# Softmax exponentials taken bank by bank instead of two banks at a time, with the work order refitted

## The edit

Each chunk gets its own exponential instruction, over one bank, and the two chunks of a pair may lie in any two free banks; before, one instruction read two neighbouring banks. Each exponential waits for the scores of its own chunk only and gives its bank back by itself. TensorE still writes the scores of two chunks in a row. The planner's durations for the exponentials and its weights for durations change with that, and all the constants from which `make_order` computes due times have new values, so that the order of the instructions on every engine is another one. The diff, with the tables of constants cut:

```diff
@@ -270,59 +270,59 @@
...
 AFTER = {
-    0: {"load": 1.499, "stats": 4.424, "ln": 4.629, "ctx": 0.522},
-    1: {"ctx": 1.295, "gate": 6.12, "project": 2.355, "stats": 5.23, "ln": 1.274},
...
+    0: {"load": 3.2022, "stats": 0.748, "ln": 1.0684, "ctx": 0.0},
+    1: {"ctx": 1.2363, "gate": 3.0693, "project": 1.6758, "stats": 4.4569, "ln": 1.0273},
...
 }
 PACE = {
-    0: 8.043, 1: 28.0, 6: 6.711, 7: 24.852, 3: 6.44, 4: 21.0, 9: 6.0, 10: 21.008
+    0: 8.0, 1: 28.0, 6: 6.8016, 7: 26.0, 3: 6.0, 4: 21.0, 9: 7.5379, 10: 20.0122
 }
 STOP = {
-    1: 3.0, 7: 3.03, 4: 4.696, 10: 4.51
+    1: 3.0, 7: 3.0, 4: 3.5, 10: 3.4361
 }
 LEAD = {
...
 COST = {
-    1: {"op": 0.0018, "max": 1.0, "val": 1.78},
-    7: {"op": 0.0018, "max": 1.0, "val": 1.84},
-    4: {"spread": 0.662, "max": 0.393},
-    10: {"spread": 0.553, "max": 0.87},
+    1: {"op": 0.0018, "max": 1.0, "val": 1.2},
+    7: {"op": 0.0018, "max": 1.0, "val": 1.2099},
+    4: {"spread": 0.39748, "max": 1.178},
+    10: {"spread": 0.38986, "max": 1.0524},
 }
...
 GAP = {
-    0: 12.023, 1: 16.108, 6: 21.417, 7: 3.838, 3: 11.251, 4: 9.221, 9: 14.797, 10: 10.574
+    0: 1.8866, 1: 12.0862, 6: 2.5203, 7: 11.421, 3: 13.8912, 4: 32.8257, 9: 16.4101, 10: 12.3563
 }
 SCORES_GAP = {
-    0: 18.817, 1: 4.396, 6: -7.451, 7: -30.774, 3: -10.111, 4: -15.468, 9: 7.155, 10: 8.561
+    0: 12.4841, 1: 6.4592, 6: 6.7933, 7: 2.4208, 3: 6.5224, 4: 4.8771, 9: 8.3979, 10: 10.3516
 }
 VALUES_AT = {
-    0: 0.562, 1: 0.6, 6: 0.837, 7: 0.6, 3: 0.621, 4: 0.6, 9: 0.61, 10: 0.597
+    0: 0.7639, 1: 1.0009, 6: 0.5997, 7: 0.6, 3: 0.5737, 4: 0.0129, 9: 0.6, 10: 0.0993
 }
-EXPAND, PROJECT = 10.034, -2.468
+EXPAND, PROJECT = 7.7527, 4.964
...
@@ -775,39 +775,38 @@
         un, c = CHUNKS[g]
         t, n = un.t, un.n
         tiles = len(t.tiles(c // t.heads))
-        if g % 2:
-            return
-        deps = []
-        if c == 0:
-            deps.append(("ACT", ("job", n, t.shift_job)))
-            if t.wide:
-                deps.append(("DVE", ("job", n, t.last_low)))
-        self.part("PE", "scores", due, one, (0.45 if t.wide else 0.12) * tiles, deps, 0.25)
-        deps = [("PE", ("scores", g))]
+        if g % 2 == 0:
+            deps = []
+            if c == 0:
+                deps.append(("ACT", ("job", n, t.shift_job)))
+                if t.wide:
+                    deps.append(("DVE", ("job", n, t.last_low)))
+            self.part("PE", "scores", due, one, (0.45 if t.wide else 0.12) * tiles, deps, 0.25)
+        deps = [("PE", ("scores", g - g % 2))]
         if g >= PROBS:
             deps += self.chunk_parts(g - PROBS)
-        self.part("ACT", "exp", due, one, 0.96 if tiles == 2 else 0.6, deps)
+        self.part("ACT", "exp", due, one, 0.58 if tiles == 2 else 0.38, deps)
 
     def values(self, due, one):
         _, n, pair = one
         un = UNITS[n]
         t = un.t
-        deps = exps = [("ACT", ("scores", un.chunk + c)) for c in t.chunks_of(pair)[::2]]
+        deps = [("ACT", ("scores", un.chunk + c)) for c in t.chunks_of(pair)]
         if pair == 0:
             if t.wide:
-                deps = deps + [("ACT", ("job", n, t.last_val))]
+                deps.append(("ACT", ("job", n, t.last_val)))
             elif un.p == 0:
-                deps = deps + [("ACT", ("pre", t.sub, un.u, m)) for m in of_kind(t.sub, "val")]
+                deps += [("ACT", ("pre", t.sub, un.u, m)) for m in of_kind(t.sub, "val")]
             if n:
-                deps = deps + [("ACT", ("close", n - 1))]
+                deps.append(("ACT", ("close", n - 1)))
         tiles = len(t.tiles(pair))
         self.part("PE", "values", due, one, 0.43 * tiles, deps, 0.25)
         if t.wide:
             if pair == 0 and un.wide_at:
                 old = self.wide[un.wide_at - 1]
-                exps = [*exps, ("PE", ("job", old.n, old.t.sum_job))]
+                deps = [*deps[:t.chunks_of(0)[-1] + 1], ("PE", ("job", old.n, old.t.sum_job))]
             adds = t.adds(pair) - (t.adds(pair - 1) if pair else 0)
-            self.part("POOL", "add", due, one, 1.3 * adds, exps)
+            self.part("POOL", "add", due, one, 1.3 * adds, deps)
 
     def close(self, due, one):
         n = one[1]
@@ -857,9 +856,6 @@
                 return 2
             return int(what[0] in ("pre", "job"))
 
-        def paired(what):
-            return what[0] == "scores" or is_max(what)
-
         def beside(r):
             return sum(k in banks for k in (r - 1, r + 1))
 
@@ -868,7 +864,7 @@
 
         def pick(what):
 
-            if paired(what):
+            if is_max(what):
                 r = min(side_by_side(), key=lambda r: beside(r) + beside(r + 1))
                 found = [r, r + 1]
             else:
@@ -893,7 +889,7 @@
                         continue
                     if e == "PE" and takes(what):
                         use = "scores" if what[0] == "scores" else "ring"
-                        if len(banks) < takes(what) or paired(what) and not side_by_side():
+                        if len(banks) < takes(what) or is_max(what) and not side_by_side():
                             continue
                         if held[use] + takes(what) > {"ring": RING, "scores": SLOTS}[use]:
                             continue
@@ -913,7 +909,7 @@
                     for g, r in zip((what[1], what[1] + 1), pick(what)):
                         self.score_at[g] = r, last[r]
                         last[r] = "scores", g
-                        owner[("ACT", what), r] = r, "scores"
+                        owner[("ACT", ("scores", g)), r] = r, "scores"
                         held["scores"] += 1
                 elif e == "PE" and takes(what):
                     found = pick(what)
@@ -1217,7 +1213,7 @@
         def emptied(g):
 
             un, c = CHUNKS[g]
-            return exp_done.sem, exp_done.at(un.n, c // 2 * 2 + 2)
+            return exp_done.sem, exp_done.at(un.n, c + 1)
 
         def room(one):
 
@@ -2077,24 +2073,23 @@
                 def exps(g):
                     un, c = CHUNKS[g]
                     t, n = un.t, un.n
-                    act.wait_ge(scores_full.sem, scores_full.at(n, c + 2))
+                    act.wait_ge(scores_full.sem, scores_full.at(n, c + 1))
                     if g >= PROBS:
                         old, co = chunk_before(g, PROBS)
                         pair = co // old.t.heads
                         act.wait_ge(av_done.sem, av_done.at(old.n, pair + 1))
                         if old.t.wide:
                             act.wait_ge(weight_step.sem, weight_step.at(old.n, old.t.adds(pair)))
-                    pair = c // t.heads
+                    pair, h = divmod(c, t.heads)
                     tiles = t.tiles(pair)
                     r, nt = t.rows(tiles[0]), len(tiles)
-                    b = score_bank(g)
-                    src = ring[0:r, b:b + 2, 0:nt * N].rearrange("p h (m q) -> p h m q", m=nt)
+                    src = ring[0:r, score_bank(g), 0:nt * N].rearrange("p (m q) -> p m q", m=nt)
                     if t.wide:
                         first = (un.chunk + 2 * pair) % PROBS
-                        to = probs[0:r, first:first + nt, :].rearrange("p m (h q) -> p h m q", h=2)
+                        to = probs[0:r, first:first + nt, h * N:(h + 1) * N]
                     else:
-                        to = probs[0:r, g % PROBS:g % PROBS + 2, 0:nt * N].rearrange("p h (m q) -> p h m q", m=nt)
-                    act.activation(to, src, ACT.Exp, scale=t.scale).then_inc(exp_done.sem, 2)
+                        to = probs[0:r, g % PROBS, 0:nt * N].rearrange("p (m q) -> p m q", m=nt)
+                    act.activation(to, src, ACT.Exp, scale=t.scale).then_inc(exp_done.sem, 1)
 
                 def close(n):
                     un = UNITS[n]
```

More of the change, by code:

```diff
@@ L272 @@
 AFTER = {
-    0: {"load": 1.499, "stats": 4.424, "ln": 4.629, "ctx": 0.522},
-    1: {"ctx": 1.295, "gate": 6.12, "project": 2.355, "stats": 5.23, "ln": 1.274},
-    3: {"project": 0.0, "stats": 4.338, "ln": 1.261, "ff": 0.15, "ffout": 1.652, "keys": 1.526, "queries": 1.162, "val": 1.909},
-    4: {"turn": 0.829, "back": 1.85, "project": 1.708, "fold": 3.151, "keys": 0.981, "val": 0.35, "stats": 3.915, "ln": 0.0, "queries": 0.599},
-    6: {"turn": 0.991, "back": 0.273, "project": 3.856, "stats": 1.216, "ln": 2.956, "ff": 1.057, "ffout": 6.542},
@@ new lines @@
+    1: {"ctx": 1.2363, "gate": 3.0693, "project": 1.6758, "stats": 4.4569, "ln": 1.0273},
+    3: {"project": 3.4865, "stats": 4.5, "ln": 1.105, "ff": 0.0, "ffout": 3.2146, "keys": 1.7529, "queries": 1.6341, "val": 1.5892},
+    4: {"turn": 1.184, "back": 1.0333, "project": 1.805, "fold": 0.6796, "keys": 1.0313, "val": 1.2, "stats": 4.5, "ln": 0.8418, "queries": 1.0971},
+    6: {"turn": 0.0, "back": 1.0749, "project": 0.0647, "stats": 3.3547, "ln": 3.1742, "ff": 5.2442, "ffout": 0.3791},
+    7: {"project": 1.164, "stats": 4.8911, "ln": 1.0485},
@@ L282 @@
```

(38 more changed lines are left out.)

## The program it belongs to

```python
def _attn(xq, ctx, wq, wkv, wo, bo):
    q = _heads(xq @ wq)
    k, v = jnp.split(ctx @ wkv, 2, axis=-1)
    k = _heads(k)
    v = _heads(v)
    ...
    sim = jnp.einsum('bhnd,bhmd->bhnm', q, k) * DH ** (-0.5)
    a = jax.nn.softmax(sim, axis=-1)
    o = jnp.einsum('bhnm,bhmd->bhnd', a, v)
    o = o.transpose(0, 2, 1, 3).reshape(xq.shape[0], xq.shape[1], MID)
    return o @ wo + bo
...
x = _attn(attn_in, attn_in, sa_wq, sa_wkv, sa_wo, sa_bo) + x
...
x = _attn(cross_in, ctx_n, ca_wq, ca_wkv, ca_wo, ca_bo) + x
...
h = jax.nn.gelu(ffn_in @ ff_w1 + ff_b1, approximate=False)
x = h @ ff_w2 + ff_b2 + x
```

## Where the time went without the edit

| quantity | value |
|---|---|
| median of 3 runs | 5925.9 us (5922.57 to 5927.59) |
| the profiled execution: time, span | 5942.8 us, 5941.0 us |
| TensorE matmul busy (PE) | 5433.4 us, 91% |
| VectorE busy (DVE) | 4393.0 us, 74% |
| ScalarE busy (ACT) | 3259.3 us, 55% |
| GpSimd busy (POOL) | 2543.8 us, 43% |
| mean granted TensorE clock | 0.951 |
| exponentials | 2048 instructions, 1949.1 us |

### Its profile

One profiled execution on the slowest core, in us unless ns is written; L12 is line 12 of the kernel. 1 busy time (PEld: TensorE's weight loads), 2 busy tenths in 40 slices (PEclk: granted clock), 3 DMA queues, 4 the chain that ended last, 5 costly groups with the idle time before them and its releaser, 6 DMA issues. The chain is left out here.

```text
span 5941.0 us, 164056 instructions
## 1 busy us (share of the span) xinstructions
PE 5433.4 (91%) x66584; PEld 3128.8 (53%) x66584; DVE 4393.0 (74%) x6682; ACT 3259.3 (55%) x5626; POOL 2543.8 (43%) x2193
## 2 busy tenths in 40 slices
PE   5899999999999999999999999999989999999967
PEld 4554555555455455555545546565544545556442
DVE  6887776667888867576888886767788887767633
ACT  3455566565455566656455555655555555665634
POOL 2643535444344444444344344444534445344420
PEclk8998999999899999999999999999999999999975
DMA  4010010101001000010100101010100100101000
GB/s 104 12 40 17 14 29 9 37 12 41 18 16 43 13 26 19 21 25 17 43 13 26 31 11 34 12 32 15 35 22 14 38 17 15 29 10 36 10 17 6
DMA packets 282335, 145.67 MB, mean 25 GB/s; under 512 B 151517, under 2 KB 266813, under 8 KB 281470
## 3 DMA queue, kind: packets, MB, share of 16 engines
q1 hardware_dynamic: 281598, 135.17, 9.4%
HBM read 112.39 MB, written 3.01 MB: 19 GB/s over the span
## 5 line engine op out<-in xcount | busy, mean ns | idle before, releaser
L2459 DVE TENSOR_REDUCE max_part<-ring 128x2 f32<-128x800 f32 (+2 forms) x2304 | 2264.7, 1011 | 647.4 <-PE ring L1599 640.8
L2097 ACT ACTIVATE probs<-ring 128x1024 f32<-128x1024 f32 (+1 forms) x2048 | 1949.1, 969 | 1326.0 <-PE ring L1599 837.9
L1575 POOL TENSOR_TENSOR weight_sum<-weight_sum,probs 128x512 f32<-128x512 f32 (+1 forms) x1408 | 1825.2, 1296 | 350.4 <-ACT probs L2097 217.9
L1575 POOL TENSOR_TENSOR weight_sum<-probs 128x512 f32<-128x512 f32 x256 | 330.2, 1290 | 1984.6 <-ACT probs L2097 1564.5
L1599 PE MATMUL o_acc<-probs,region 128*64 128x256 f32 (+1 forms) x6656 | 908.3, 393 | 6.1 <-ACT probs L2097 3.2
L1599 PE MATMUL ring<-qop,region 64*128 64x256 f16 x9984 | 779.8, 271 | 22.8 <-DVE max_part L2459 8.2
L1599 PEld LDWEIGHTS ring<-qop,region 64*128 64x128 f16 x9984 | 450.8, 95 | 244.3 <-issue 118.8
L1599 PEld LDWEIGHTS o_acc<-probs,region 128*64 128x64 f32 (+1 forms) x6656 | 415.9, 137 | 281.3 <-issue 140.1
L1599 PE MATMUL o_acc<-probs,x_nv 128*32 128x256 f32 x6656 | 501.7, 420 | 37.0 <-ACT probs L2097 34.0
L1599 PE MATMUL ring<-shift_q,shift_k 64*128 64x256 f16 (+1 forms) x3840 | 529.8, 270 | 0.0
L2483 DVE RECIPROCAL o_inv<-ring 128x256 f32<-128x256 f32 x256 | 447.2, 1750 | 87.8 <-PE ring L1599 87.4
(11 more groups left out here) (191 smaller groups left out, 6966.3 us busy)
## 6 DMA issues: line engine op xcount, KB each, us to landing
stage<-in_wide SPq DMA_DIRECT2D x448, 64.0 KB, 2.0
nk<-x_nk SPq DMA_DIRECT2D x768, 25.0 KB
wo_stage<-in_wide SPq DMA_DIRECT2D x32, 512.0 KB, 4.0
ff_w<-in_ff_w SPq DMA_DIRECT2D x48, 256.0 KB, 3.5
stage<-in_wide SPq DMA_DIRECT2D x64, 128.0 KB, 2.6
v_stage<-in_wide SPq DMA_DIRECT2D x128, 64.0 KB, 2.0
ff_w<-in_ff_w SPq DMA_DIRECT2D x16, 512.0 KB, 3.7
v_stage<-kv_split SPq DMA_DIRECT2D x128, 48.0 KB, 1.7
```

Source lines behind the costliest of these rows:

```text
L1575: pool.tensor_tensor(total, before, probs[0:rows_, (un.chunk + k) % PROBS, :], ALU.add)\
L2097: act.activation(to, src, ACT.Exp, scale=t.scale).then_inc(exp_done.sem, 2)
L2459: dve.tensor_reduce(dst, src, AX.X, ALU.max).then_inc(*release(one))
```

## Measured

The kernel now needs 1.5% less time.

The kernel after takes 5836.31 us (5833.72 to 5841.02, 4 runs) against 5926.74 us for the kernel before: ratio 0.9845, 95% interval 0.9828 to 0.9862. That is 90 us less.

The account below looks back on a forecast made before the run. The prediction took TensorE, busy 91% of the span, to bound the kernel. It summed 5926 - 39 (bank waits) + 52 (waits for ScalarE's output) = 5939 us and predicted 5940 us, between 5860 and 6030.

Parts of the forecast that it names:

- TensorE is the bound, and what can move is its idle time: TensorE, busy 91% of the span, gets no less to do; only its idle time, about 508 us, can move.
- 351 us more on ScalarE: Split exponentials add 306 us over 1792 full pairs and 45 us over 256 narrow ones; ScalarE goes from 55% to 61%.
- TensorE waits 52 us longer for what ScalarE makes: TensorE's some 190 us of waits for ScalarE's output grow like load over free share, 1.22 to 1.55: +52 us.
- The first bank of a pair comes back 0.4 us earlier: Earlier bank return removes half of TensorE's 77.7 us of waits for banks that exponentials free: 39 us less.
- Neighbouring banks aren't needed for scores: TensorE's scores no longer need two neighbouring banks; listed among what the change removes, without a size of its own.
- The new order moves the time by amounts with no direction: The new order of all work moves TensorE's idle time by unpriced amounts; it widens the range on both sides.
- The way to the other side: Banks delay scores: probs waits halve (-65 us), quarter of 102.6 us for maxima goes; 5840 to 5870 us; chance faster 0.37.

## Review

### Why the prediction missed

The main cause of the 90 us is single exponentials in freely chosen banks, together with an order of work that suits them: neither gives it alone, and with scores in neighbouring banks the new order lost all of the gain (ratio 1.0040 instead of 0.9845). With the order of the kernel before held on every engine, the new machinery gave 0.6% (ratio 0.9941). The remaining 1.0% (0.9845/0.9941) came with the new order, and that order is worth nothing without the machinery: with it and the old machinery the kernel took 6024 us, 1.26% more than before. In the new order the free choice of banks was worth 2.0% (5958.5 us without it) and the split of one exponential over two banks into two another 0.9%.

The steps of the prediction, one by one:

- **TensorE is the bound, and what can move is its idle time.** The first half held: it was busy 91% of the span before and 92% after, with the same 66,584 matmuls. The second half was incomplete. Between the profiled executions idle time fell by 27 us but busy time by 83 us, beside a mean granted clock that rose from 0.951 to 0.962. The 0.951 is low for that kernel: by (1 - clock) x span the clock withheld 291 and 222 us in these two executions, but 258 and 225 us on average in executions near the two medians. Where TensorE had been busy 1.06 of 2 us, the next windows showed the clock at 0.50, which is 1.2 GHz, for about 10 us. The sum had no term for the clock.
- **351 us more on ScalarE, 171 ns for each full pair and 175 ns for each of the 256 short pairs at the end of the keys.** Mis-sized: it was 125 us. Each 128x512 instruction did take the 599 ns that the 171 ns go by, but two in a row took 1.09 us, not 1.20: they overlap. A full pair's own cost by busy time rose from 1800.1/1792 = 1.005 to 1921.3/1792 = 1.072 us, 68 ns. The short pairs, which the prediction calls narrow though wide heads have them too, added 20 us and not 45.
- **TensorE waits 52 us longer for what ScalarE makes.** This step had the wrong sign. With the exponentials split in the old order and nothing else changed, ScalarE was busy 114 us longer and TensorE's waits for what it makes went from 194 to 189 us; in the kernel after they were 162 us. Scaling waits with load over free share treats them as a queue at ScalarE; but ScalarE stood idle 1234 us before its exponentials in the kernel after, nearly all of it until TensorE's scores were there. It had room for the 125 us, and the largest of TensorE's waits for it, those for a bank, shrank.
- **The first bank of a pair comes back 0.4 us earlier, and half of the 77.7 us of waits for banks goes.** The mechanism is real and the size was too large: with the split alone, in the old order, these waits were 71.4 us and the kernel gained 0.3%; in the kernel after they were 56.0 us.
- **Neighbouring banks aren't needed for scores.** It was named and given no price. This is the term that failed most. In the old order it was worth only about 0.3%, hardly more than the noise; in the new order it was worth 2.0%, some 116 us: scores in neighbouring banks raised the waits for maxima, which themselves need two neighbouring banks, from 85.3 to 130.7 us, and those for banks with exponentials from 56.0 to 74.3 us.
- **The new order moves the time by amounts with no direction.** It was used to widen the range alone. The direction depended on the machinery: the new tables of due times with joined exponentials and neighbouring banks took 6008 us, the old tables with single exponentials and free banks 5996 us, a loss of 1.1 to 1.2% each, and both halves together gained 1.55%. A price for each part summed could not have found that.
- **The way to the other side**, fewer waits for banks and maxima, was the one that happened. It put 65 us on exponentials and 26 us on maxima; measured were 40 and 17 us. Its own terms, 5926 - 65 - 26, give 5835 us and not the 5840 to 5870 us stated, and the range ended at 5860, above them. That the kernel came out at 5836.3 us, so near to this 5835, is luck in the size: other waits rose, idle time in all fell by 27 us only, and part of the rest stands beside the better clock, for which it had no term.

What stays open: why the new order suits the free banks. Which of its many changed tables does it, for wide or narrow units, was not tried. Nor was the old machinery given tables fitted afresh, so it isn't shown how much of the last 1.0% the old machinery could have had from a better order of its own. That the clock's gain follows from shorter waits is argued, from the two clocks and from one fall behind a gap; no run changed the clock alone. Time withheld does not go with idle time over the kernels: the new order with the old machinery stood idle 590 us, 82 more than the kernel before, and the clock withheld 283 us against 291. In the old order with free banks the waits for maxima were 119.2 us, more than the 102.6 before, and still the kernel was faster, with 242 us withheld by the clock (in a profiled execution of 5898.7 us, at the lower end of that kernel's runs).

### What to carry to other kernels

When a planned kernel is bound by one engine, here busy 91% of the span, a resource constraint (here: two scores in neighbouring banks) is priced by lifting it and fitting the order again; lifting it with the old order showed 0.6% of what became 1.55%, and lifting it with unfitted due times showed a loss of 1.05%. To tell machinery from order, hold the order of every engine and change only the machinery, in both directions, and nudge both plans once to see how far chance reaches (here 0.5 to 0.7%). Read the time that the granted clock withholds beside the idle time, over several executions of each kernel: one profile of each gave 69 us here, the executions near the medians 33 us.

### What the runs showed of the hardware

Consecutive exponentials overlap. The timeline of ScalarE in the kernel after (start, length of the group in us, count at the end):

```profile
2341.84 1.09 ACT L2092 ACTIVATE probs<-ring 128x512 f32<-128x512 f32 x2 [2.64 <-PE ring L1595]
...
2348.45 2.06 ACT L2092 ACTIVATE probs<-ring 128x512 f32<-128x512 f32 x4 [0.59 <-PE ring L1595]
```

By the mean of 599 ns, two alone would be 1.20 us and four 2.40 us: each instruction begins about 0.11 us before the one ahead of it ends. The Trainium skill, ScalarE: Activation LUTs, in the section What ACT_TABLE_LOAD costs, puts the overlap of ACTIVATEs back to back at about 93 ns; the trace agrees in kind, with 0.11 us here. So the price of cutting an instruction in two is less than the difference of the durations, as long as the halves follow each other.

The second is the clock: waits of 0.82 and 0.17 us between 2568 and 2571 us of the kernel before stood ahead of about 10 us at half clock, time that the profile counts as busy. Over the whole span the mean clock of one kernel was not the same in every execution: it went from 0.950 to 0.957 over 31 of the kernel before, whose times went from 5918.59 to 5956.31 us. The twelve slowest of them, from 5939.69 us on, had 0.950 to 0.953, the ten fastest 0.955 to 0.957.
